# Window attention with a depthwise convolution: V in pairs of windows, convolution contiguous in PSUM

**Trace summary.** One profiled execution on the slowest core, in us unless ns is written; L12 is line 12 of the kernel. 1 busy time (PEld: TensorE's weight loads), 2 busy tenths in 40 slices (PEclk: granted clock), 3 DMA queues, 4 the chain that ended last, 5 costly groups with the idle time before them and its releaser, 6 DMA issues.

```text
span 635.0 us, 26356 instructions; the slowest of 8 cores (623.0 to 635.0 us)
## 1 busy us (share of the span) xinstructions
PE 544.1 (86%) x12117; PEld 414.4 (65%) x12117; DVE 351.8 (55%) x542; ACT 278.3 (44%) x419; POOL 303.3 (48%) x203
## 2 busy tenths in 40 slices
PE   0789999899799999998899999899899999995453
PEld 0556767678667767788566777688577777783221
DVE  8786777642376666623556667413657766332321
ACT  2765666531375644512564455312565553115000
POOL 8344344424557666316476664315577563147000
PEclk9989999898999999999999999798999999897767
DMA  7932232212389999520799999420698976213569
GB/s 182 295 39 39 36 37 38 43 27 36 43 128 161 156 151 129 94 45 2 116 131 163 151 150 147 64 36 2 110 178 122 118 111 78 53 35 67 117 117 167
DMA packets 229885, 62.15 MB, mean 98 GB/s; under 512 B 225424, under 2 KB 229136, under 8 KB 229520
## 3 DMA queue, kind: packets, MB, share of 16 engines
q1 hardware_dynamic: 229776, 60.47, 61.7%
HBM read 14.05 MB, written 12.85 MB: 42 GB/s over the span
## 4 chain that ended last, share of the span: by engine, by line
PE 76%; DVE 7%; DMA 5%; SPq 5%; issue 3%; ACT 3%; POOL 0%; ACTq 0%; DVEq 0%; POOLq 0%
PE ps L492 20%; PE ps L548 15%; PE ps L578 14%; PE ps L505 12%; PE ps L597 10%; DMA O<-vc 4%; PE ps L521 3%; SPq L312 3%; ACT vc L717 2%; DVE bna L808 2%; DVE O L871 1%; SPq L317 1%; DMA PT<-ph 1%; PE ps L463 1%; ACT xf L678 1%
## 5 line engine op out<-in xcount | busy, mean ns | idle before, releaser
L492 PE MATMUL ps<-xn,wqk 128*128 128x392 f16 x768 | 147.0, 340 | 9.6 <-DVE taps L898 3.8
L492 PEld LDWEIGHTS ps<-xn,wqk 128*128 128x128 f16 x768 | 70.2, 98 | 66.4 <-issue 15.2
L597 PE MATMUL ps<-O,wp 128*128 128x392 f16 x384 | 81.9, 368 | 34.7 <-DMA O<-vc 33.9
L505 PEld LDWEIGHTS ps<-wv,xn 128*64 128x64 f16 x3072 | 88.0, 110 | 22.6 <-issue 19.5
L548 PE MATMUL ps<-vc,PT 64*64 64x64 f16 x3072 | 98.2, 235 | 4.1 <-issue 2.9
L505 PE MATMUL ps<-wv,xn 128*64 128x128 f16 x3072 | 98.1, 220 | 2.5 <-issue 2.5
L578 PE MATMUL ps<-vc,taps 128*128 128x64 f16 x1536 | 90.9, 251 | 9.1 <-DVE O L871 5.6
L393 POOL TENSOR_TENSOR Pn<-Pn,rs 128x784 f32<-128x784 f32 x32 | 48.0, 1501 | 105.0 <-DVE rs L862 105.0
L548 PEld LDWEIGHTS ps<-vc,PT 64*64 64x64 f16 x3072 | 92.4, 125 | 8.5 <-issue 4.8
L578 PEld LDWEIGHTS ps<-vc,taps 128*128 128x128 f16 x1536 | 89.0, 127 | 11.4 <-DVE O L871 6.2
L597 PEld LDWEIGHTS ps<-O,wp 128*128 128x128 f16 x384 | 37.6, 104 | 72.1 <-DMA O<-vc 30.3
(11 more groups left out here) (66 smaller groups left out, 538.1 us busy)
## 6 DMA issues: line engine op xcount, KB each, us to landing
out_x<-xb SPq DMA_DIRECT2D x64, 196.0 KB, 4.2
xb<-in_x SPq DMA_DIRECT2D x34, 196.0 KB, 5.1
xb<-in_x SPq DMA_DIRECT2D x2, 1568.0 KB, 16.0
xb<-in_x SPq DMA_DIRECT2D x2, 784.0 KB, 11.6
xb<-in_x SPq DMA_DIRECT2D x2, 588.0 KB, 8.2
PT<-ph SPq DMA_TRANSPOSE x64, 4.0
O<-vc SPq DMA_TRANSPOSE x64, 4.6
O<-in_w_qk_t SPq DMA_DIRECT2D x1, 512.0 KB, 6.1
```

Source lines behind the costliest of these rows:

```text
L492: m = nc.tensor.matmul(tokens(ps[:, QKB + g % 2, 0:ROW]), wqk[:, u, kc, h * P:(h + 1) * P], xn[:, v, r % 2, kc, :, 0:T], start=(n == 0 and ...
L505: m = nc.tensor.matmul(ps[DH * e:DH * (e + 1), VB + b, j % WB * CP:(j % WB + 1) * CP], xn[:, u, r % 2, kc, j], wv[:, v, kc, e], start=(n = ...
L597: m = nc.tensor.matmul(tokens(ps[:, bank + ob, 0:ROW]), wp[:, u, e, ob * P:(ob + 1) * P], xc_t(r)[:, v, :, DH * e:DH * e + T], start=(n == ...
```

**Timings so far.**

- time, median of 3 runs: 636.33 us (634.86 to 638.38)
- the profiled execution: 637.01 us; span of its slowest core 635.0 us
- busy: PE / VectorE / ScalarE / GpSimd: 86% / 55% / 44% / 48% of the span
- granted TensorE clock, slowest core: 0.951
- chain that ended last: TensorE: 76%
- of it L492 (q, k), L548 (attention times V), L578 (convolution), L505 (V): 20%, 15%, 14%, 12%
- chain: DMA `O<-vc` (transposes): 4%

**Computes.**

```python
x = (x - bn_mean) * bn_gamma / sqrt(bn_var + EPS) + bn_beta      # per channel
xw = windows(x)                                  # (b, C, 7, 7)
q, k = einsum('oc,bchw->bohw', w_qk, xw)         # 4 heads of 64
v = einsum('oc,bchw->bohw', w_v, xw)
attn = softmax(einsum('bnqd,bnkd->bnqk', q, k) / 8)
x_spa = einsum('bnqk,bnkd->bnqd', attn, v)
xc = x_spa * attn_w + dw3(v) * c3_w + dw5(v) * c5_w + dw7(v) * c7_w + v
out = shortcut + einsum('oc,bchw->bohw', w_proj, image(xc))
```

**Change tried.** V is kept in pairs of windows per channel (YW 4 to 2), so a bank of V goes out in two instructions on each of ScalarE and VectorE. The convolution of one channel pair writes 64 neighbouring words of its bank, where before the words of its eight channel pairs alternated; the two readers of a convolution bank reorder in their reads. The diff, in its core:

```diff
-    YW = 4
+    YW = 2
...
         def v_parts(u, r, b):
-            x0 = (r * N2 + b * WB) // YW
-            return (vq[:, u, x0], ps[:, VB + b].rearrange("p (y c) -> p c y", y=YW))
+            x0, n = (r * N2 + b * WB) // YW, WB // YW
+            return [(vq[:, u, x0 + m], ps[:, VB + b].rearrange("p (x y c) -> p x c y", x=n, y=YW)[:, m])
+                    for m in range(n)]
...
-            return (ps[:, CONVB[n]].rearrange("p (w c) -> p w c", c=CB), O_all[:, :, n * CB:(n + 1) * CB])
+            return (ps[:, CONVB[n]].rearrange("p (c w) -> p w c", c=CB), O_all[:, :, n * CB:(n + 1) * CB])
...
-                            to = ps[:, bank].rearrange("p (x y c) -> p x y c", y=YW, c=CB)[:, :, :, c]
+                            to = ps[:, bank, c * NW:(c + 1) * NW].rearrange("p (x y) -> p x y", y=YW)
...
-                nc.scalar.mul(*v_parts(0, r, b), 1.0 / UP).then_inc(v_hi, 1)
+                for dst, src in v_parts(0, r, b):
+                    m = nc.scalar.mul(dst, src, 1.0 / UP)
+                m.then_inc(v_hi, 1)
...
-                nc.scalar.mul(tmp[:, m % 2], ps[:, CONVB[n]], 1.0 / (UP * UP_OUT)).then_inc(conv_act, 1)
+                nc.scalar.mul(tmp[:, m % 2].rearrange("p (w c) -> p w c", c=CB), conv_bank(n)[0],
+                              1.0 / (UP * UP_OUT)).then_inc(conv_act, 1)
...
-                low(*v_parts(1, r, b), 1.0 / UP, v_parts(0, r, b)[0]).then_inc(v_lo, 1)
+                for (dst, src), (high, _) in zip(v_parts(1, r, b), v_parts(0, r, b)):
+                    m = low(dst, src, 1.0 / UP, high)
+                m.then_inc(v_lo, 1)
```

**After the run.** Run time went down by 3.9%.

The kernel takes 611.68 us (median of 4 runs, 609.39 to 612.80) against 635.60 before: a ratio of 0.961, 95% interval 0.957 to 0.966. The profiled execution took 612.3 us, with a span of 610.3 us on its slowest core.

The account below looks back on a forecast made before the run. The prediction took TensorE to bound the kernel, busy for 86% of the span. From 636 us it took 28 for attention and 12 for the convolution, and added 2 for splitting V's reads: 598 us, range 574 to 634.

Parts of the forecast that it names:

- 1.0 to 1.3 us a stage: Attention times V: reading V in pairs, 4 bytes apart, returns most of the rate, 1.0 to 1.3 us in each of 32 stages.
- The step that failed: the convolution: Convolution: contiguous PSUM writes help, less what shorter reads take back; 1 us later half, perhaps 2 earlier, 12 over four images.
- "some" of the write's gain back: Convolution: reads going from runs of four values to runs of two take back part of the contiguous write's gain; unsized.
- The forecast's strongest way to a slower kernel: Convolution: runs of two halve pace, 57 to 90 ns, adding 50 us; attention returns at most 42; about 645; slower chance 0.11.
- For the convolution alone it named 622 us: Whole kernel: if only the convolution gains and attention does not, it ends at about 622 us; no separate chance given.
- 28 of the attention's gain: Attention stages: with DMA engines over 90% busy, shorter rows begin waiting for transposes, leaving 0.9 us a stage, 28 us.
- The smaller steps: V copies: split reads cost VectorE about 0.25 us a bank, ScalarE a little less; 2 us lost where an image begins.
- GpSimd's eight adds at the end of an image: After an image's last attention: eight banks take GpSimd 10.0 us against 10.9 of matmuls, so that convolution half gains 1 us.

**Why the forecast came out, and which of its steps did not.**

**What made the kernel faster.** Attention times V streams V as the moving operand. With V in groups of four windows the values lay 8 bytes apart, and 96 matmuls took 2.98 us; with pairs they lie 4 bytes apart, and the same matmuls take 1.64 us. That is 32 x 1.34 = 43 us of TensorE time. With pairs alone, the convolution's writes left interleaved, the kernel took 611.6 us, as with the whole change (611.7, from 635.6); so this is the cause of the measured gain. (The kernel before took 636.7 us beside the runs with one part of the change alone.) The forecast read it off the trace: a pair of these matmuls took as long (62 ns) for 64 columns as a pair of V's projection (61 ns) for 128. It expected 1.0 to 1.3 us a stage in TensorE, in 32 stages; 1.34 came.

**The step that failed: the convolution.** The forecast counted 12 us of gain there and said that reading V in runs of two takes "some" of the write's gain back. It takes all of it and a little more. Without this term the sum, forecast as 598 us (574 to 634), is 636 - 28 + 2 = 610, against 611.7 measured:

| V | PSUM | attention, 96 | convolution, 96 | kernel |
|---|---|---|---|---|
| fours | interleaved (before) | 2.98 us | 5.47 us | 635.6 us |
| fours | contiguous | 2.97 | 2.95 | 617.3 |
| pairs | interleaved | 1.64 | 5.69 | 611.6 |
| pairs | contiguous (after) | 1.64 | 5.69 | 611.7 |
| singles | contiguous | 1.64 | 10.77 | 698.3 |

The slower of two sides sets the convolution's pace: the interleaved write 57 ns a matmul, reading in runs of two 59, in single values 112, and 31 with runs of four and a contiguous write. Per run that is 59 / 32 = 1.9 and 112 / 64 = 1.75 ns: with short runs the number of separate runs counts, not the values. The 31 ns with runs of four need not be a price of runs, since a pair of V's projection takes 61 ns for 128 columns without any gap. The attention before fits: 62 ns for 64 values 8 bytes apart, 1.9 ns for every two of them. So the two halves of the change, worth 25 and 19 us alone, exclude one another in the convolution, which lost 16 x 0.22 = 3.5 us at the upper clock.

The forecast's strongest way to a slower kernel was that runs of two would halve the convolution's pace, from 57 to 90 ns (half the pace would be 114); 59 came. For the convolution alone it named 622 us, where its own terms give 636 - 12 = 624; the contiguous write alone measured 617.3.

The Trainium skill (Advanced Engine Details and Errata, SBUF Cachelines) has lines of 16 bytes and asks for two accesses to one line for full performance; the grouping agrees with the 1.9 ns for every two values 8 bytes apart, but two were not enough here: they read at about half the pace of four (62 ns against 34). Its section PSUM Cachelines says that a write that is not contiguous slows matmuls; the 5.47 against 2.95 us agrees, as long as the reads leave room to see it.

**What reached the end.** TensorE saved 43 - 3.5 = 39 us and the kernel gained 24. The forecast had let 28 of the attention's gain through, because shorter rows would wait for transposes on full DMA engines. The size was about right (24 + 3.5), but by luck: in the second and third image TensorE's waits for transposes did not grow (0.6 to 0.4 us and 2.6 to 2.3, medians of the cores). By image, from ScalarE's first copy of the summed output `xc` to that of the next image (median of the cores of the profiled runs):

| stretch | before | after | gain |
|---|---|---|---|
| start to end of image 1 | 166.0 us | 160.6 us | 5.4 |
| image 2 | 136.9 | 128.9 | 8.0 |
| image 3 | 136.6 | 132.5 | 4.1 |
| image 4 | 130.3 | 122.8 | 7.5 |
| last projections | 58.1 | 60.5 | -2.4 |

A full gain would be 8 x 1.34 - 0.9 = 9.8 us an image. The first image falls 4.4 us short of it, although the DMA engines are under 40% busy in most of it. What grew are TensorE's stops in the middle of a stage, where the program waits for nothing and the profile names no releaser ("issue"): from 9.5 to 21.0 us (medians of the cores; 8.2 to 13.1 before, 18.0 to 22.9 after), most of the 15 us that did not reach the end. One of them, in the chain of the kernel after (start us, us, what, matmuls):

```profile
219.33 0.28 PE ps L493
219.61 0.78 issue
220.39 2.03 PE ps L493 x11
```

In 118 of the 134 stops over 0.4 us on the eight cores, a packet of the instruction queue had landed 1.2 to 1.7 us before the stop ended (59 of 60 before the change); such packets come about 5 us apart. That points to a TensorE that overtakes the loading of its own instructions, but no run varied it, so it is not shown. With V in fours and contiguous writes, which shortened the convolution in place of the attention, these stops stayed at 10.4 us.

In the fourth image, where nothing is loaded, most rows take 11.9 us after 13.2, the whole 1.34. In the third the queue that issues transfers has no pause; its timeline on core 4 (start us, us, transfer, count):

```profile
319.92 4.31 SPq L313 DMA_TRANSPOSE O<-vc  x2
324.33 3.95 SPq L300 DMA_TRANSPOSE PT<-ph  x2
328.32 1.33 SPq L318 DMA_DIRECT2D out_x<-xb  x2
329.70 2.82 SPq L324 DMA_DIRECT2D xb<-in_x  x2
332.63 4.75 SPq L313 DMA_TRANSPOSE O<-vc  x2
```

The four kinds of transfer come round after 12.7 us here, as long as the rows there (12.7 to 13.0 on that core). That alone does not make the queue the limit. With the loads cut to a seventh most rows of the third image came down to 12.2 us or less, though the transposes stayed; but the image took 130.3 us and the kernel 610.4, so of the 5.7 us that this image lacks the loads explain 2.2 at most, within the spread of the cores. The stops in mid-stage grew there from 0.4 to 3.4 us, and with the loads cut they were 1.4.

The last projections lost time to the clock. On core 4, before and after, each in its own fence (start us, us, work, idle before):

```profile
615.79 4.10 PE L597 MATMUL ps<-O,wp 128*128 128x392 f16 x12 [6.35 <-DMA O<-vc]
620.27 2.46 PE L597 MATMUL ps<-O,wp 128*128 128x392 f16 x12 [0.37 <-DMA O<-vc]
```

```profile
583.46 4.10 PE L598 MATMUL ps<-O,wp 128*128 128x392 f16 x12 [6.32 <-DMA O<-vc]
588.35 4.10 PE L598 MATMUL ps<-O,wp 128*128 128x392 f16 x12 [0.79 <-DMA O<-vc]
```

The same 12 matmuls take 2.2 us at the upper level of 2.4 GHz and 4.1 at the lower; after the change more of them fall on the lower, the mean granted clock of these stretches on core 4 being 0.69 after 0.76. Over the cores these matmuls took 27.3 us after 24.9 (medians), with the same idle time. The same happened in some rows of the first image, where the forecast expected nothing: on core 4 12 q and k matmuls took 3.8 us in place of 2.2. Filling the waits ahead of them brought the clock back but not the time of that image (161.8 us after 160.6). Stops in mid-stage are the larger part there, 9.7 us after 4.1 (10.4 with the waits filled); what causes them is open.

**The smaller steps.** A bank of V costs VectorE 0.15 us more (0.25 was forecast) and ScalarE 0.17; TensorE's waits for VectorE's half of k grew from 0.3 to 1.1 us in all on the slowest core; the forecast had put 2 us on this. GpSimd's eight adds at the end of an image, forecast as the next limit, did not come into play, since the convolution stayed as long; with fours and contiguous writes, where it fell to half, they did: eight banks in 9.99 us ended that stretch.

**What to carry to other kernels.**

Price a strided moving operand by the runs it breaks into: compare nanoseconds per column with a stage whose operand is contiguous. Where a layout serves two readers, measure each half of a change alone: here none of the three layouts tried served both, and gains of 25 and 19 us together made 24. When one stage shrinks, list the engine's waits again by what ended them, those without a releaser too: here they took most of what did not reach the end.

**What was not expected of the hardware.**

The convolution bound by its interleaved write followed the granted clock, and the one bound by short reads did not. Before, 192 matmuls (windows, granted clock third from the end):

```profile
290.18:301.10 10.92, 10.89 (x192) 10.72 (x192) 4.54 (x7) 3.59 (x6) 9.44 (x8) 1.00 0.01 3
152.64:165.10 12.46, 12.46 (x192) 12.30 (x192) 4.54 (x7) 3.58 (x6) 9.36 (x8) 0.86 0.01 2
```

After:

```profile
262.20:267.90 5.70, 5.70 (x99) 5.63 (x98) 1.77 (x4) 1.20 (x2) 1.50 (x1) 1.00 0.08 17
279.90:291.30 11.40, 11.36 (x192) 11.19 (x192) 4.56 (x7) 3.59 (x6) 9.48 (x8) 0.85 0.01 3
```

Before, 192 matmuls take 10.9 us at 1.00 and 12.5 at 0.86; after, 96 take 5.7 at 1.00 and 192 take twice that, 11.4, at 0.85. With single values the pace stayed near 0.1 us a matmul even at 0.50. In these runs the reading of short runs kept a pace of its own, 1.75 to 1.9 ns a run, at either clock.
